# Quantisation on turned coordinates and a layer norm on ScalarE in the key stage of an eight-core perceiver kernel

**Trace summary.** One profiled execution on the slowest core, in us unless ns is written; L12 is line 12 of the kernel. 1 busy time (PEld: TensorE's weight loads), 2 busy tenths in 40 slices (PEclk: granted clock), 3 DMA queues, 4 the chain that ended last, 5 costly groups with the idle time before them and its releaser, 6 DMA issues.

```text
span 380.6 us, 12809 instructions; the slowest of 8 cores (366.7 to 380.6 us)
## 1 busy us (share of the span) xinstructions
PE 287.2 (75%) x5145; PEld 211.4 (56%) x5145; DVE 229.8 (60%) x805; ACT 146.4 (38%) x465; POOL 145.4 (38%) x287
## 2 busy tenths in 40 slices
PE   0020862689798896999799798488999999649994
PEld 0020721557686775888578787434666666426441
DVE  5899697896688778778635867362432242336111
ACT  0740685615455355667536656301211111112111
POOL 0570615947995556963539545113000000000000
PEclk9999967879679868999659969879999999977998
DMA  2369105350677515750567779707699999999800
GB/s 33 23 170 273 48 3 55 38 64 4 85 130 112 118 19 99 114 99 3 63 173 153 185 147 291 262 2 233 183 296 262 276 304 281 279 327 296 321 2 14
DMA packets 140673, 55.57 MB, mean 146 GB/s; under 512 B 102787, under 2 KB 121455, under 8 KB 140614
## 3 DMA queue, kind: packets, MB, share of 16 engines
q1 hardware_dynamic: 126662, 54.17, 56.9%
q10 hardware_dynamic: 13952, 0.58, 2.3%
HBM read 48.70 MB, written 0.26 MB: 129 GB/s over the span
## 4 chain that ended last, share of the span: by engine, by line
PE 59%; DVE 11%; POOL 7%; issue 5%; ACT 4%; DMA 3%; ACTq 1%; SPq 0%; POOLq 0%; DVEq 0%
PE ps_qk L1564 7%; PE ps_acc L1624 4%; PE ps_v L1584 4%; PE ps_acc L1131 4%; PE ps_v L1131 3%; DVE ring L1172 3%; DMA ring<-ring_vo 3%; PE ps_acc L1854 2%; PE ps_pt L1108 2%; PE ps_o L1109 2%; DVE ring L1159 2%; PE ps_pt L1109 2%; PE ps_o L1108 2%; PE ps_qk L1839 2%; POOL dif L670 2%
## 5 line engine op out<-in xcount | busy, mean ns | idle before, releaser
L806 POOL TENSOR_TENSOR pn<-e,oz 128x480 f32<-128x480 f32 x44 | 45.1, 1025 | 3.5
L793 POOL TENSOR_TENSOR e<-fs,mx 128x160 f32<-128x160 f32 x44 | 20.3, 461 | 40.7 <-DVE mx L1287 40.7
L1302 DVE STREAM_TRANSPOSE pt<-pn 128x512 f32<-128x512 f32 x44 | 30.8, 700 | 7.0 <-POOL pn L806 5.0
L911 ACT ACTIVATE e<-e 128x160 f32<-128x160 f32 x44 | 14.8, 336 | 41.6 <-POOL e L793 41.3
L1816 POOL MEMSET e_mhalf<- 64x1 f32 x1 | 0.1, 97 | 77.8 <-DVE x L1759 77.8
L1109 PE MATMUL ps_o<-wc,ring 128*128 128x32 f16 (+1 forms) x352 | 25.8, 191 | 2.8 <-issue 2.8
L1108 PE MATMUL ps_pt<-wc,ring 128*128 128x32 f16 (+1 forms) x352 | 25.6, 192 | 2.6 <-ACT ys L906 2.6
L1109 PE MATMUL ps_pt<-wc,ring 128*128 128x32 f16 (+1 forms) x352 | 25.7, 193 | 1.7 <-issue 1.7
L1108 PE MATMUL ps_o<-wc,ring 128*128 128x32 f16 (+1 forms) x352 | 25.7, 191 | 0.0
L1108 PEld LDWEIGHTS ps_o<-wc,ring 128*128 128x128 f16 x352 | 22.5, 102 | 2.3 <-issue 2.3
L1108 PEld LDWEIGHTS ps_pt<-wc,ring 128*128 128x128 f16 x352 | 22.2, 102 | 2.7 <-ACT ys L906 2.7
(11 more groups left out here) (389 smaller groups left out, 832.0 us busy)
## 6 DMA issues: line engine op xcount, KB each, us to landing
ring<-L_attn_wkv SPq DMA_DIRECT2D x40, 256.0 KB, 5.9
ring<-L_ffn_ew SPq DMA_DIRECT2D x36, 256.0 KB, 10.7
ring<-L_attn_wq SPq DMA_DIRECT2D x20, 256.0 KB, 5.3
ring<-L_attn_wo SPq DMA_DIRECT2D x20, 256.0 KB, 6.1
ring_qk<-L_attn_wq SPq DMA_DIRECT2D x12, 256.0 KB, 5.1
ring_qk<-L_attn_wkv SPq DMA_DIRECT2D x12, 256.0 KB, 4.3
ring_vo<-L_attn_wkv SPq DMA_DIRECT2D x12, 256.0 KB, 4.4
ring_vo<-L_attn_wo SPq DMA_DIRECT2D x12, 256.0 KB, 5.1
```

The lines of the kernel that those rows point to most:

```text
L793: pool.tensor_tensor(e[:, x % 3, :, :], fs[:, x % 2, :, :], mx[:, x % 2, :].unsqueeze(2).to_broadcast([P, GB, K]), ALU.subtract).then_inc( ...
L806: pool.tensor_tensor(pn[:, x % 2, :, 0:PB * K].rearrange("p u (i k) -> p u i k", i=PB), e[:, x % 3, :, :].unsqueeze(2).to_broadcast([P, GB ...
L911: act.activation(e[:, x % 3, :, :], e[:, x % 3, :, :], ACT.Exp, scale=SC).then_inc(S["exp_ready"], 1)
L1302: dve.transpose(pt[:, x % 2, :], pn[:, x % 2, :, :].rearrange("p u c -> p (u c)")).then_inc(S["pt_ready"], 1)
```

**Timings so far.**

- time, median of 3 runs: 380.85 us (377.42 to 381.96)
- span of the profiled execution, slowest core (core 7): 380.6 us, clock 0.885
- spans of all cores in it: 366.7 to 380.6 us
- busy: TensorE, VectorE, ScalarE, GpSimd: 75%, 60%, 38%, 38%
- last vector operation of `prepare` begins: 37.50 us
- first TensorE work of the main block begins: 38.41 us

**Computes.**

```python
def _layernorm(x, axis=-1, eps=1e-05):
    m = jnp.mean(x, axis=axis, keepdims=True)
    v = jnp.var(x, axis=axis, keepdims=True)
    return (x - m) / jnp.sqrt(v + eps)

def _quantize(coords, num_bits=10):
    cmin = coords.min(axis=1, keepdims=True)
    cmax = coords.max(axis=1, keepdims=True)
    scale = (2 ** num_bits - 1) / (cmax - cmin + 1e-06)
    q = jnp.floor((coords - cmin) * scale)
    return jnp.clip(q, 0, 2 ** num_bits - 1).astype(jnp.int32)

keys = [_morton_key(q), _morton_key(qt), _hilbert_key(q), _hilbert_key(qt)]   # qt: x and y exchanged
inds_sorted = [jnp.argsort(kk, axis=1) for kk in keys]
# feats = _layernorm(x): gathered by these lists; the rest of the layer, attention and experts follow
```

**Modification.** The coordinates are turned raw by TensorE as soon as they have arrived; the minima and the negated scale are turned as well, each copied over 128 columns, so that all 128 partitions have them. The quantisation then runs on 128 partitions x 24 elements instead of 6 x 512, and its last operation writes the integer coordinates of both orders in three operations. The division has fewer operations, most of them linked so that each waits only for the one before the last. The layer norm's sums, subtraction, square and scaling go to ScalarE, with one of the two clears between the sums and the scaling. Eight loads of `W_conv3`, issued by ScalarE before, are issued by SyncE, ahead of its wait for the features. GpSimd makes `iota`, `ind` and `off` before it waits for the variance.

```diff
@@ -187,6 +191,17 @@
             for c in range(3):
                 sp_.dma_start(co[c * B:(c + 1) * B, :], a["ctx_4096"][:, c, :]).then_inc(s_c, 16)
             sp_.dma_start(xt[:, :], a["x"].rearrange("b c n -> (b c) n")).then_inc(s_x, 16)
+            with nc.allow_non_contiguous_dma(reason="small weights, transposed once"):
+                sp_.wait_ge(s_d, 3)
+                for b in range(B):
+                    sp_.dma_start(keep["w3f"][b * C:b * C + C, b, :], a["L0_xattn_W_conv3"][:, 0:C].rearrange("o c -> c o")).then_inc(late["w3_loaded"], 16)
+                for i in range(1, 2):
+                    for h in range(GH):
+                        sp_.dma_start(keep["w3"][32 * h:32 * h + 8, i, :],
+                                      a["L0_xattn_W_conv3"][:, 32 * i + 8 * h:32 * i + 8 * h + 8].rearrange("o c -> c o")).then_inc(late["w3_loaded"], 16)
+                for r in range(2):
+                    sp_.dma_start(keep["w3"][64 * r:64 * r + 64, 2 + r, :],
+                                  a["L0_xattn_W_conv3"][:, 64:128].rearrange("o c -> c o")).then_inc(late["w3_loaded"], 16)
             sp_.wait_ge(s_feat, 1)
             sp_.dma_start(scratch["feats"], ft[:, :]).then_inc(s_fout, 16)
             sp_.wait_ge(s_fout, 16)
@@ -206,9 +221,6 @@
             pool.affine_select(out=keep["ident"][:, :], in_=keep["ident"][:, :], compare_op=ALU.not_equal, fill=1.0,
                                base=0, pattern=[[-1, P]], channel_multiplier=1).then_inc(s_id, 1)
             link(pool.memset(mhalf[:, :], -0.5))
-            pool.wait_ge(s_var, 1)
-            pool.tensor_tensor(rstd[:, :], veps[:, :], mhalf[:, :], ALU.pow).then_inc(s_rstd, 1)
-
             pool.iota(keep["iota"][:, :], pattern=[[1, N]], base=0, channel_multiplier=0,
                       allow_small_or_imprecise_dtypes=True)
 
@@ -226,6 +238,9 @@
                                     pattern=[[0, GB], [1, 32]], channel_multiplier=-K))
             link(pool.affine_select(out=ov, in_=ov, compare_op=ALU.is_ge, fill=NEG, base=K - 1,
                                     pattern=[[0, GB], [-1, 32]], channel_multiplier=K))
+
+            pool.wait_ge(s_var, 5)
+            pool.tensor_tensor(rstd[:, :], veps[:, :], mhalf[:, :], ALU.pow).then_inc(s_rstd, 1)
 
             for l, o in list(enumerate(OUTC))[1:]:
                 t = keep["same"][l]
@@ -276,23 +291,24 @@
                     act.dma_start(wcr[i][0:o, :], a[cv]).then_inc(s_w, 16)
                     act.dma_start(bl[i][:, :], a[b].rearrange("(e u) -> e u", u=1)).then_inc(s_w, 16)
 
-
-                act.wait_ge(s_d, 3)
-                for b in range(B):
-                    act.dma_start(keep["w3f"][b * C:b * C + C, b, :], a["L0_xattn_W_conv3"][:, 0:C].rearrange("o c -> c o")).then_inc(late["w3_loaded"], 16)
-                for i in range(1, 2):
-                    for h in range(GH):
-                        act.dma_start(keep["w3"][32 * h:32 * h + 8, i, :],
-                                      a["L0_xattn_W_conv3"][:, 32 * i + 8 * h:32 * i + 8 * h + 8].rearrange("o c -> c o")).then_inc(late["w3_loaded"], 16)
-                for r in range(2):
-                    act.dma_start(keep["w3"][64 * r:64 * r + 64, 2 + r, :],
-                                  a["L0_xattn_W_conv3"][:, 64:128].rearrange("o c -> c o")).then_inc(late["w3_loaded"], 16)
-
             def clear(t):
                 words = t[:, :, :, :].rearrange("p j h c -> p (j h c)").bitcast(F32)
                 act.activation(words, zero[:, :].to_broadcast([P, words.shape[-1]]), ACT.Copy)
 
+            act.wait_ge(s_x, 16)
+            act.activation(xsq[:, :], xt[:, :], ACT.Identity, accum_out=total[:, :]).then_inc(s_var, 1)
+            act.wait_ge(s_var, 1)
+            act.activation(nmean[:, :], total[:, :], ACT.Copy, scale=-1.0 / N).then_inc(s_var, 1)
+            act.wait_ge(s_var, 2)
+            act.activation(xc[:, :], xt[:, :], ACT.Identity, bias=nmean[:, 0:1]).then_inc(s_var, 1)
+            act.wait_ge(s_var, 3)
+            act.activation(xsq[:, :], xc[:, :], ACT.Square, accum_out=square[:, :]).then_inc(s_var, 1)
+            act.wait_ge(s_var, 4)
+            act.activation(veps[:, :], square[:, :], ACT.Copy, scale=1.0 / N, bias=LN_EPS).then_inc(s_var, 1)
+            act.wait_ge(s_d, 1)
             clear(keep["dbd"][0])
+            act.wait_ge(s_rstd, 1)
+            act.activation(ft[:, :], xc[:, :], ACT.Copy, scale=rstd[:, 0:1]).then_inc(s_feat, 1)
             clear(keep["dbd"][1])
             act.wait_ge(s_w, 16 * 3 * 2)
             act.wait_ge(s_turned, 1)
@@ -319,10 +335,14 @@
         @block.tensor
         def _(pe):
             pe.wait_ge(s_id, 1)
-            pe.wait_ge(s_q, 1)
+            pe.wait_ge(s_c, 48)
             for j in range(NC):
-                last = pe.transpose(ps_q[:, j * 64:j * 64 + R3], qf[:, j * P:(j + 1) * P], keep["ident"][0:R3, 0:R3])
+                last = pe.transpose(ps_q[:, j * 64:j * 64 + R3], co[:, j * P:(j + 1) * P], keep["ident"][0:R3, 0:R3])
             last.then_inc(s_qt, 1)
+            pe.wait_ge(s_lim, 1)
+            pe.transpose(ps_q[:, 256:256 + R3], cmin[:, 0:1].to_broadcast([R3, P]), keep["ident"][0:R3, 0:R3]).then_inc(s_qt, 1)
+            pe.wait_ge(s_lim, 2)
+            pe.transpose(ps_q[:, 320:320 + R3], ncscale[:, 0:1].to_broadcast([R3, P]), keep["ident"][0:R3, 0:R3]).then_inc(s_qt, 1)
             pe.wait_ge(s_w, 16 * 3 * 2)
             for i, o in enumerate(OUTC):
                 last = pe.transpose(ps_w[0:64, 320 + 64 * i:320 + 64 * i + o], wcr[i][0:o, :], keep["ident"][0:o, 0:o])
@@ -345,46 +365,44 @@
 
             link(dve.memset(top[:, :], float(2 ** BITS - 1)))
             dve.wait_ge(s_c, 48)
-            link(dve.tensor_reduce(out=cmin[:, :], in_=co[:, :], axis=AX.X, op=ALU.min))
+            dve.tensor_reduce(out=cmin[:, :], in_=co[:, :], axis=AX.X, op=ALU.min).then_inc(s_lim, 1)
             link(dve.tensor_reduce(out=cmax[:, :], in_=co[:, :], axis=AX.X, op=ALU.max))
-            link(dve.tensor_scalar(out=cmax[:, :], in0=cmax[:, :], scalar1=cmin[:, 0:1], scalar2=1e-6,
-                                   op0=ALU.subtract, op1=ALU.add))
-
-            num, rng, inv, quo, rh, rl, qh, ql, res, prod = (dq[:, i:i + 1] for i in range(10))
-            link(dve.tensor_copy(rng, cmax[:, :]))
-            link(dve.reciprocal(inv, rng))
-            link(dve.tensor_tensor(quo, top[:, :], inv, ALU.mult))
-            for whole, high, low in ((rng, rh, rl), (quo, qh, ql)):
-                link(dve.tensor_scalar(out=high.bitcast(I32), in0=whole.bitcast(I32), scalar1=-4096, scalar2=None,
-                                       op0=ALU.bitwise_and))
-                link(dve.tensor_tensor(low, whole, high, ALU.subtract))
-            link(dve.tensor_copy(res, top[:, :]))
-            for x_, y_ in ((qh, rh), (qh, rl), (ql, rh), (ql, rl)):
-                link(dve.tensor_tensor(prod, x_, y_, ALU.mult))
-                link(dve.tensor_tensor(res, res, prod, ALU.subtract))
-            link(dve.tensor_tensor(res, res, inv, ALU.mult))
-            link(dve.tensor_tensor(cscale[:, :], quo, res, ALU.add))
-            link(dve.tensor_scalar(out=qv[:, :], in0=co[:, :], scalar1=cmin[:, 0:1], scalar2=cscale[:, 0:1],
-                                   op0=ALU.subtract, op1=ALU.mult))
-            link(dve.tensor_copy(qi[:, :], qv[:, :]))
-            link(dve.tensor_copy(qf[:, :], qi[:, :]))
-            link(dve.tensor_tensor(gt[:, :], qf[:, :], qv[:, :], ALU.is_gt))
-            link(dve.tensor_tensor(qf[:, :], qf[:, :], gt[:, :], ALU.subtract))
-            dve.tensor_scalar(out=qf[:, :], in0=qf[:, :], scalar1=0.0, scalar2=float(2 ** BITS - 1),
-                              op0=ALU.max, op1=ALU.min).then_inc(s_q, 1)
-
-            dve.wait_ge(s_x, 16)
-            link(dve.bn_stats(out=stats[:, :], in_=xt[:, :]))
-            link(dve.bn_aggr(out=mv[:, :], in_=stats[:, :]))
-            dve.tensor_scalar(out=veps[:, :], in0=mv[:, 1:2], scalar1=LN_EPS, scalar2=None, op0=ALU.add).then_inc(s_var, 1)
-            dve.wait_ge(s_rstd, 1)
-            dve.tensor_scalar(out=ft[:, :], in0=xt[:, :], scalar1=mv[:, 0:1], scalar2=rstd[:, 0:1],
-                              op0=ALU.subtract, op1=ALU.mult).then_inc(s_feat, 1)
-            dve.wait_ge(s_qt, 1)
-            src = ps_q[:, 0:NC * 64].rearrange("p (j q) -> p j q", j=NC)
-            for v, order in enumerate(((0, 1, 2), (1, 0, 2))):
-                for i, c in enumerate(order):
-                    link.beside(dve.tensor_copy(T[:, v, i, :].rearrange("p (j b) -> p j b", b=B), src[:, :, c * B:(c + 1) * B]))
+            dve.wait_ge(s_lim, 1)
+
+            rng, inv, quo, rh, rl, qh, ql, left, rest = (dq[:, i:i + 1] for i in range(9))
+
+            def high(out, whole):
+                return dve.tensor_scalar(out=out.bitcast(I32), in0=whole.bitcast(I32), scalar1=-4096, scalar2=None, op0=ALU.bitwise_and)
+
+            raw = ps_q[:, 0:NC * 64].rearrange("p (j q) -> p j q", j=NC)[:, :, 0:R3]
```

(48 more changed lines are left out.)

**After the run.** The kernel now needs 1.2% less time.

The changed kernel takes 375.49 us (median of 17 runs, 370.85 to 392.99), the kernel before 379.19 us (median of 17, 375.71 to 394.87). The medians lie 3.7 us apart. The ratio is 0.9879, 95% interval 0.9844 to 0.9915: 4.6 us less (0.0121 x 379.19), with an interval of 3.2 to 5.9. Both kernels have executions in which the cores of a die run at a lower granted clock; they stand in the medians and are left out of the ratio.

A forecast was written before the change was run, and what follows sets the result against it. VectorE was taken to bound the first 38 us; its key steps would begin 5.8 us earlier, but SyncE's weight-load issues would leave 3.7 us of gain, shifting later stages whole: 377.1 us, range 372.5 to 380.8.

The forecast's parts named there:

- VectorE bounds the block before the change: First 38 us, ahead of the main block: VectorE ends the keys at 37.80 us, TensorE reads them at 38.41.
- estimate of the division: VectorE, first block: nineteen linked steps on 6x1 become fourteen, partly overlapped, taking about 2.0 us.
- the turned scale: First block, ahead of the key steps: turning the scale costs about 0.4 us.
- the short operations: VectorE's new quantisation: five operations on 128x24 and three writes, about 1.5 us, replace six passes.
- six old passes: VectorE's old quantisation, replaced by short operations: six passes, taken to be like the one of 0.68 us.
- SyncE becomes the last engine and keeps part of the gain: End of the first block: SyncE's weight-load issues become the later end, so 3.7 of VectorE's 5.8 us are gained.
- The size of what SyncE keeps: End of the first block: features scaled by 13.3 us, SyncE ends at 34.1, TensorE starts near 34.7 instead of 38.4.
- The later stages shift whole: After the first block: later stages follow the same chain and shift whole; a transfer-heavy end might give some back.
- The way to a slower kernel: SyncE's queue: W_conv3 loads delay the feature store to about 20 us, TensorE 3 us later, 384 us; over 2% slower: 0.04.

**Why the prediction was right, and where its sum was off.**

**Main cause.** The kernel is 4.6 us faster (3.2 to 5.9) because its main block starts 4.8 us earlier, at 33.7 us in the mean of eight cores instead of 38.5. VectorE has the keys ready 6.9 us earlier, as it quantises rows turned to 128 partitions, divides in fewer operations and has no layer norm left; SyncE, which issues weight loads until 32.8 us, keeps about 2 us of it. The first block is a chain of its own ahead of everything; nothing else in the kernel changed. With the changed first block kept and only its end put off, to 43.0 and to 54.3 us, the kernel became slower than the kernel before, by 5.3 +- 1.2 and 13.8 +- 0.8 us for 4.5 and 15.9 us of start (mean span of a core, from dies whose median clock was above 0.88).

**The time.** The forecast was 377.1 us, 3.7 below 380.85, the median of three executions; the kernel before has 379.19 in the median of 17, and the changed one 375.49. The forecast lies 1.6 us too high, and its count began 1.7 us too high. Its gain of 3.7 lies in the measured interval of 3.2 to 5.9.

**VectorE bounds the block before the change: right.** It ended its keys at 37.80 and TensorE read them at 38.41. After, the key steps begin at 8.75 us (9 forecast) and end at 30.89 (32 forecast). The estimate of the division (2.0 us forecast, 4.80 to 6.75 measured), of the turned scale (0.4, measured 6.75 to 7.18) and of the short operations (1.5, measured 7.18 to 8.65) held. What makes them cheap is the shape: the comparison took 0.68 us on 6 partitions x 512 and 0.18 us on 128 x 24, hardly more than the 0.15 us of a 6 x 1 operation. The Trainium skill ("VectorE: DVE Perf Modes", section on the TRN2 errata) says that operations reading SBUF pay a fixed cost per instruction, so that small operands cost little less than larger ones; these three numbers agree. The prediction called six old passes "like the 0.68 us one"; two of them took that, the other four 0.41 to 0.53, and all six 3.3 us, from 8.40 to 11.70.

**The key steps shortened too, from 22.96 to 22.14 us: not counted, and the rows point to GpSimd's order.** The first of their rounds took 2.94 us before and 1.93 after. Before, GpSimd's two large operations on `off` ran beside it, and two rows of VectorE lasted as long as they did (core 7):

```profile
15.84 0.76 POOL L225 TENSOR_SCALAR_AFFINE_SELECT off<-off 128x512 bf16<-128x512 bf16 x1
15.97 0.75 DVE L407 SCALAR_TENSOR_TENSOR p_X<-p_mk,p_X 128x24 int32<-128x24 int32 x2
...
16.66 0.81 DVE L409 TENSOR_TENSOR p_u<-p_X,p_mn 128x8 int32<-128x8 int32 x2
16.75 0.72 POOL L227 TENSOR_SCALAR_AFFINE_SELECT off<-off 128x512 bf16<-128x512 bf16 x1
```

After, GpSimd has `off` done by 5.5 us, and the same two rows, beside smaller operations of GpSimd, take 0.34 and 0.38 us (core 0):

```profile
9.70 0.34 DVE L425 SCALAR_TENSOR_TENSOR p_X<-p_mk,p_X 128x24 int32<-128x24 int32 x2
9.98 0.38 DVE L427 TENSOR_TENSOR p_u<-p_X,p_mn 128x8 int32<-128x8 int32 x2
```

The kernels with one half of the change agree on all cores. With the quantisation alone `off` was made beside the first round still, which took 2.72 to 2.73 us, and the key steps 23.3 to 23.4. With the rest of the change alone the round took 2.07 to 2.23 us and the key steps 21.1 to 21.7. In all these kernels, and with the weight loads moved, the last round, with GpSimd idle, took 1.66 to 1.68 us. No kernel moved GpSimd's work alone. In the changed kernel the 0.8 us bought nothing, as SyncE ended the block.

**SyncE becomes the last engine and keeps part of the gain: right, and shown.** VectorE won 6.9 us and the block 4.8. With the sixteen weight loads issued in the main block instead, it started at 31.3 to 31.6 us on every core, 2.2 us sooner in the mean, and 0.6 us behind the keys.

**The size of what SyncE keeps: the step that was off.** The prediction let SyncE end at 34.1 us and TensorE start at 34.7, a gain of 3.7 us instead of the measured 4.8 (5.1 on the profiled cores). SyncE ended at 32.83 and TensorE started at 33.32 on the profiled core. Of the 1.3 us, 0.6 are the features, stored at 12.72 and not 13.3, since ScalarE's sums ended at 8.57 instead of 9.0 and its scaling followed the clear at once. The other 0.7 are the store and the issues behind it, 20.1 us instead of 20.8: the sixteen weight loads took 12.53 us instead of 13.17. The change of block was 0.1 shorter.

**The later stages shift whole: right for a shift of this size.** Six kernels had another start of the main block (each half of the change alone, the weight loads moved, twice, and two or seven stores more). Over them the mean core span moved by 0.93 us per us of start against the kernel before on the same chip (sum of the products of the two shifts over the sum of the squared start shifts, 363 / 389). Seven stores more weigh most in it, with 0.87; the other five give 1.05. Single executions hide this: in the profiles the mean core took 213.4 us from the start of the main block to that of the attention stage before and 215.3 after, though no instruction there differs, and single cores of the profiled executions took 206 to 222. It is the cores with the higher granted clock that are short: over the 48 cores of six profiles (before, after, the two halves, the loads moved, seven stores more) the time from the start of the main block to the end correlates with the core's mean clock by -0.83. Four of the eight cores of the kernel with the weight loads moved, all of which started the main block at 31.3 to 31.6 us, show it (span and mean granted clock of each core):

```profile
core 1: 358.7 us, clock 0.922
core 2: 359.4 us, clock 0.922
...
core 4: 370.5 us, clock 0.882
...
core 6: 369.7 us, clock 0.896
```

The metric takes the slowest, and so 2 us of start can vanish in it.

**The way to a slower kernel did not come.** It had the eight loads of W_conv3, now ahead of the feature store in SyncE's queue, hold the store until about 20 us. They were issued by SyncE from 2.67 to 10.69 us, and the store at 12.72 then took the same 2.28 us to land as before (2.3 us on seven cores, 2.95 on one). Two microseconds were left between them.

**Which part did it.** Neither alone gives the whole. The quantisation alone brought the start to 35.1 us and the rest alone (layer norm on ScalarE, loads on SyncE, GpSimd's order) to 35.7, VectorE last in both. Together they put VectorE at 30.9 and so hand the end of the block to SyncE; their 3.4 and 2.8 us add up to 6.2, near VectorE's own 6.9, and not to the block's 4.8, for that reason. With the rest alone the time was about 3 us lower than the start explains (0.9826), which stays open.

**What to carry to other kernels.**

Where a block ends with all its engines, write down the end of each before costing a change: the gain stops at the second latest, here SyncE with sixteen load issues, which the shares of busy time don't count. Work on few partitions and long rows, which must be turned anyway, is worth turning first if its constants can be turned along. A shift of a whole program by a few microseconds is best read at the start of the next block, which lay within 2 us over the cores of either kernel, and not in the time of the slowest core, which moves by more than that from run to run.

**What the runs showed of the hardware.**

- A store of 128 KB took 2.3 us from its issue to the next one when nothing large stood ahead of it, and 6.2 us behind weight loads of the same queue that were still landing. The Trainium skill ("DMA: Bandwidth & Descriptors", section on queues, rings and completion order) says that SyncE has one row of rings and that each DMA engine takes descriptors in ring order; the 6.2 us agree with that. They don't show that the queue alone does it: with the quantisation changed alone, SyncE's store at 11.0 to 12.3 us took 2.6 to 4.0 us beside W_conv3 loads that ScalarE had issued until 11.3 to 12.4.
- Sixteen issues of 256 KB loads took SyncE 12.5 to 13.2 us, 0.8 us each, while a single transfer of 128 KB took 0.48 to 0.58 us to issue. Of the sixteen the first four took 0.53 us each, the last four 0.97, on the changed kernel's core 0. At 4.2 MB in 12.5 us, some 335 GB/s, an estimate from these rows, the issues seem to go at the pace of the transfers; that wasn't tried.
- The cores of one execution, with the same instructions, took 209 to 222 us from the start of the main block to the attention stage (kernel before) and 206 to 218 (weight loads moved); their mean granted clocks over the program ranged from 0.88 to 0.92.
- Two VectorE operations on 128x24 int32 took 0.75 us together beside a GpSimd operation on 128x512 bf16 of 0.76 us, and 0.34 us where GpSimd ran smaller operations (128x128 f32). The first round of the key steps repeats it on all cores of the two kernels that make `off` late.
